# Decoder layer on one core: four feed-forward parts as long passes ahead of a jump, and one copy moved from VectorE to ScalarE

## The diff under test

ScalarE copies the turned features 0, 1, 2, 4, 6 and on, and VectorE 3, 5, 7 and on, where ScalarE had the even and VectorE the odd ones; the counts that TensorE waits for follow. The four feed-forward parts ahead of the branch are computed in one pass of 128 columns of weights each, where they had four passes of 32 columns. The constant AHEAD is 4, as the number was that it stands for.

```diff
-            turned=4 * G, turn_s=2 * G, turn_v=2 * G, gmat=G, g_ready=G,
+            turned=4 * G, turn_s=2 * G + 1, turn_v=2 * G - 1, gmat=G, g_ready=G,
...
+        def turned_by_scalar(n):
+            return n == 1 or n % 2 == 0
+
         def after_turned(eng, n, b):
-            after(eng, "turn_s", (n + 1) // 2, b)
-            if n >= 2:
-                after(eng, "turn_v", n // 2, b)
+            by_scalar = sum(turned_by_scalar(i) for i in range(n))
+            after(eng, "turn_s", by_scalar, b)
+            if n > by_scalar:
+                after(eng, "turn_v", n - by_scalar, b)
...
             def front_turned(b):                      # ScalarE
-                for n, (w, g, half) in list(enumerate(TURNS))[0::2]:
+                for n, (w, g, half) in enumerate(TURNS):
+                    if not turned_by_scalar(n):
+                        continue
...
             def front_turned(b, half):                # VectorE
-                for n, (w, g, _) in list(enumerate(TURNS))[half * 2 * G + 1:(half + 1) * 2 * G:2]:
+                for n, (w, g, _) in list(enumerate(TURNS))[half * 2 * G:(half + 1) * 2 * G]:
+                    if turned_by_scalar(n):
+                        continue
...
-                hidden_part(b, s, hidden_place(s // 2), 4)
+                hidden_part(b, s, hidden_place(s // 2), 4 if s >= len(hidden_slots(0)) else 1)
...
+        AHEAD = 4
...
-                        x_weigh(t - 2, range(4, PT))
+                        x_weigh(t - 2, range(AHEAD, PT))
...
-                    x_weigh(t - 1, range(4) if t == T - 2 else range(PT))
+                    x_weigh(t - 1, range(AHEAD) if t == T - 2 else range(PT))
```

## The computation

```python
x = x + attn(layernorm(x))    # weights softmax(-arccosh(1 + 2 |q-k|^2 / ((1-|q|^2)(1-|k|^2))))
x = x + xattn(layernorm(x), ctx)          # softmax(q k / 8) v, 16 heads of 64
# feed-forward, on h = layernorm(x):
top1 = argmax(mean(h, axis=1) @ Wr + br)  # one of 8 experts per sequence
x = x + relu(h @ W1[top1] + b1[top1]) @ W2[top1] + b2[top1]
```

## Baseline

| | before |
|---|---|
| median of 3 runs | 1399.27 us (1398.98 to 1400.58) |
| profiled execution, its own time | 1400.48 us |
| its span in the profile | 1398.6 us |
| TensorE matmul busy | 1345.8 us (96%) |
| VectorE busy | 1029.0 us (74%) |
| ScalarE busy | 864.0 us (62%) |
| GpSimd busy | 617.8 us (44%) |
| TensorE in the chain that ended last | 84% |
| "issue" in the chain that ended last | 5% |

### Its profile

One profiled execution on the slowest core, in us unless ns is written; L12 is line 12 of the kernel. 1 busy time (PEld: TensorE's weight loads), 2 busy tenths in 40 slices (PEclk: granted clock), 3 DMA queues, 4 the chain that ended last, 5 costly groups with the idle time before them and its releaser, 6 DMA issues.

```text
span 1398.6 us, 23927 instructions
## 1 busy us (share of the span) xinstructions
PE 1345.8 (96%) x9744; PEld 682.8 (49%) x9744; DVE 1029.0 (74%) x1576; ACT 864.0 (62%) x900; POOL 617.8 (44%) x334
## 2 busy tenths in 40 slices
PE   7999999899999999999999999999999999999979
PEld 5672222487732233377652233368772233358737
DVE  1568999778758888777867878877868788967721
ACT  4539998633458888832448888842438888853310
POOL 1118898400148778600128867810107876930010
PEclk9999999999999999999999999999999999999989
DMA  6830000000300000010030000010040000000010
GB/s 172 270 124 1 2 1 1 2 0 1 128 12 1 2 1 16 2 46 1 6 133 1 1 2 16 2 47 0 1 138 2 1 1 16 1 17 1 1 64 30
DMA packets 38554, 44.24 MB, mean 32 GB/s; under 512 B 5633, under 2 KB 35545, under 8 KB 38425
## 3 DMA queue, kind: packets, MB, share of 16 engines
q1 hardware_dynamic: 38425, 42.48, 9.3%
HBM read 28.18 MB, written 14.29 MB: 30 GB/s over the span
## 4 chain that ended last, share of the span: by engine, by line
PE 84%; ACT 5%; issue 5%; DVE 4%; POOL 2%; DMA 0%; ACTq 0%; SPq 0%; DVEq 0%
PE PS L1301 16%; PE PS L1316 13%; PE PS L1388 10%; PE PS L1425 10%; PE PS L1269 8%; PE PS L1242 8%; PE PS L1180 4%; PE PS L1411 2%; PE PS L1312 2%; ACT arena_t L532 2%; PE PS L1329 2%; PE PS L1224 2%; ACT arena_t L540 2%; PE PS L1209 1%; PE PS L1095 1%
## 5 line engine op out<-in xcount | busy, mean ns | idle before, releaser
L416 POOL TENSOR_TENSOR arena_t<-arena_t 128x1024 f32<-128x1024 f32 x256 | 556.3, 2177 | 306.1 <-DVE arena_t L891 303.5
L540 ACT ACTIVATE arena_t<-arena_t 128x2048 f32<-128x2048 f32 x256 | 487.9, 1909 | 1.3 <-POOL arena_t L416 0.6
L891 DVE TENSOR_SCALAR arena_t<-PS 128x1024 f32<-128x1024 f32 x256 | 311.0, 1215 | 18.7 <-PE PS L1301 18.6
L1301 PE MATMUL PS<-kq 18*128 18x512 f32 x2048 | 292.6, 640 | 22.5 <-ACT arena_t L532 12.6
L532 ACT ACTIVATE arena_t<-PS 128x512 f32<-128x512 f32 (+1 forms) x256 | 181.0, 707 | 133.7 <-PE PS L1301 129.6
L1316 PE MATMUL PS<-arena_t,v_aug 128*32 128x512 f32 x2048 | 253.5, 599 | 2.8 <-ACT arena_t L540 2.8
L889 DVE TENSOR_SCALAR arena_t<-PS 128x512 f32<-128x512 f32 x192 | 131.8, 686 | 95.6 <-PE PS L1301 94.3
L1301 PEld LDWEIGHTS PS<-kq 18*128 18x128 f32 x2048 | 80.7, 183 | 210.6 <-issue 117.5
L392 POOL MEMSET arena_a<- 128x3328 f32 (+1 forms) x8 | 14.7, 1834 | 306.1 <-PE PS L1425 253.3
L1425 PE MATMUL PS<-arena_m,arena_a 128*128 128x256 f32 (+1 forms) x640 | 144.8, 380 | 0.4
L1388 PE MATMUL PS<-arena_m,x_xT 128*128 128x308 f32 x512 | 141.4, 424 | 2.5 <-DVE arena_t L957 2.5
(11 more groups left out here) (118 smaller groups left out, 1240.8 us busy)
## 6 DMA issues: line engine op xcount, KB each, us to landing
arena_m<-m_cols_dram SPq DMA_DIRECT2D x4, 1232.0 KB
arena_m<-n_rows_dram SPq DMA_DIRECT2D x4, 1152.0 KB
arena_w<-in_L_ffn_W_dram SPq DMA_DIRECT2D x4, 1024.0 KB, 8.9
arena_w<-in_L_ffn_W_dram SPq DMA_DIRECT2D x4, 896.0 KB, 5.1
m_cols_dram<-kq SPq DMA_DIRECT2D x4, 616.0 KB, 6.3
n_rows_dram<-kq SPq DMA_DIRECT2D x8, 308.0 KB
m_cols_dram<-arena_t SPq DMA_DIRECT2D x4, 616.0 KB, 6.6
n_rows_dram<-arena_t SPq DMA_DIRECT2D x8, 308.0 KB
```

Of the source, the lines that this page charges most:

```text
L416: pool.tensor_tensor(zt, zt, zt, ALU.mult).then_inc(sem["z_sq_pair"], 1)
L540: act.activation(root[:, q % NBUF, :], root[:, q % NBUF, :], ACT.Sqrt, bias=-1.0).then_inc(sem["rooted"], 1)
L891: dve.tensor_scalar(root[:, q % NBUF, 2 * QW:4 * QW], PS[:, pair_bank(q):pair_bank(q) + 2, :].rearrange("p j q -> p (j q)"), 0.0, 1.0, ALU ...
L1301: mm = pe.matmul(PS[:, bank, :], kT[j * S:j * S + NF, g, kt * P:(kt + 1) * P], qT[j * S:j * S + NF, g, qh * QW:(qh + 1) * QW], start=True, ...
```

## Forecast, written ahead of the run

TensorE, busy for 96% of the span, was taken as the bound. Turns 2.0, long passes 0.3 and jump gaps 2.7 us sum to 5.0 us saved; predicted 1394.6 us, range 1392.6 to 1397.6 us.

## On the chip

Run time stayed within half a per cent, down by 0.46%.

The changed kernel takes 1392.96 us (median of 18 runs) against 1399.12 us for the kernel before (18 runs): a ratio of 0.9954, 95% interval 0.9943 to 0.9965. That is 6.2 us less, with 4.9 to 8.0 us from the interval.

What follows compares the result with a forecast made beforehand.

Steps and rivals of the forecast that it cites:

- records that last longer cover the jump: At the branch behind four feed-forward parts: longer queued records outlast the sequencer's jump, saving 0.9 of about 1.2 us, three times.
- The rival that the jump waits until all queued work is done: At the same branch: the jump needs an empty queue, leaving only 2.3 us, near 1397 us; no separate chance given.
- The jump term: At the branch in three batches: 2.7 us from shorter issue gaps plus 0.3 us from the long passes themselves.
- The turns were taken as four waits of 0.50 us: Where features are turned, once per batch: TensorE's wait for VectorE's copy of the second turn goes, 2.0 us in all.
- TensorE running slow behind a gap: Behind the jumps: gaps grow to 1.99 us and TensorE then runs slow, about 1404.5 us; chance of slower 0.04.

## Afterwards

### Why the prediction held in time, and where its terms were off

The main cause of the gain is the jump. With four feed-forward parts as four passes of 32 columns ahead of the branch, TensorE stood still for 1.0 to 1.4 us behind them in three batches; with one pass of 128 columns each it doesn't stand still at all, and from the first part to the scores behind the jump the three batches went from 5.02, 4.77 and 4.65 us to 3.63 us. The long passes alone bring the kernel from 1399.09 to 1394.40 us (ratio 0.9963), most of the 6.2 us of the whole change (ratio 0.9954). The order of these passes moves the gap with the same instructions: last in line, the long ones hide it, and the short ones leave 1.7 us and more.

- **That records that last longer cover the jump** was forecast from the gap of 1.99 us behind quick records in the first batch, and the runs bear out the direction. With the long passes only in the last two parts the gap was 0 to 0.19 us; with the same instructions the other way round, the passes of 32 columns last, it was 1.70 to 2.08 us and the kernel took 1402.14 us (one run of each). The rival that the jump waits until all queued work is done, by which the gap would stand however long the records last, falls with the gap of 0. The size isn't explained: with short passes throughout, the turns moved as well, the same last records left only 0.79 to 1.28 us. The Trainium skill, "TensorE: Matmul & The Clock Gate", in the section on the array's sub-arrays, gives TensorE's queue a depth of 64; by that the 20 matmul records and as many weight loads of either order would all fit in the queue at the jump and the order wouldn't matter. Here it did (3.77 against 5.77 us from the first part to the scores in batch two), which speaks for fewer records that count; how many, no run shows.
- **The jump term was too small.** It took 0.9 us of a gap of about 1.2 us and 0.1 us for the passes themselves, three times: 3.0 us. The three stretches shrank by 1.39, 1.14 and 1.02 us, 3.55 us in all: the whole gap went. The passes themselves gave nothing that the rows show, 3.70 us for the eight records against 3.64 us for the 32.
- **The turns were taken as four waits of 0.50 us, 2.0 us in all, each coming off the end.** The size was too small for the stretch, which shrank by 0.68 to 0.69 us a batch, about 2.75 us in all: 20 transposes that follow each other at 0.11 us take 2.19 us, and the next one started 2.85 us after the first of them, 0.66 us late. The profile's row gives 0.50 us of idle time because it counts from the end of the last record. The Trainium skill, "Perfetto Trace Analysis", in the section on the per-instruction lifecycle, says that TensorE's end in the profile is estimated from the size of the instruction. That fits this trace: the row ends at 2.35 us, 0.16 us behind those 2.19 us, and that is the difference. In time the turns are worth less than their stretch: moved alone, they took 1399.09 to 1398.54 us, a ratio of 0.9992 (0.9983 to 1.0000), so about 1.1 us and 2.4 us at most. The forecast 2.0 us lies within that, the whole 2.75 us doesn't. Part of it was lost at the first batch's jump, where the gap was 2.41 to 2.55 us in the four traced kernels with the copy moved (the changed one and three variants) and 1.72 to 1.99 us in the two without: some 0.5 us, which leaves 2.25 us. Why that gap grew is open.
- **TensorE running slow behind a gap** was in the prediction only as the way to a slower kernel. That way is real: with the passes of 32 columns last, gaps of 1.70 to 2.08 us and a slow stretch behind each of them made 1402.14 us. It also stood in the profiled execution of the kernel before: behind the second batch's jump the granted clock averaged 0.72 over six microseconds and 16 records took 3.76 us in place of 1.92 us, 1.9 us lost beyond the gap itself, and in the changed kernel the clock there was 1.00. But over whole executions the granted clock averaged 0.993 at the median of both kernels (17 executions before, 18 after) and 0.991 in that profiled one, so how much of the timed gain it makes is open. The long passes alone won 5.2 us (3.4 to 7.0) where their three gaps make 3.55 us, and that interval holds both readings.

So 5.0 us were forecast by the sum (1394.3 us; the prediction names 1394.6 us) and 6.2 us (4.9 to 8.0) measured, near the fast end of its range. The jump is worth more than its term, and the turns' stretch is longer than theirs though not all of it shows in the time. The traced parts make 2.75 + 3.55 - 0.42 us (the longer first gap) = 5.9 us, so the slow stretch isn't needed to explain the time.

### What to carry to other kernels

Ahead of a branch, put last the work that runs in few long records: here the same work in many quick passes side by side left TensorE idle at the jump for 0.8 to 2.1 us. Look at what follows such a gap too, since the granted clock can fall behind it and cost more than the gap. Measure a stretch from start to start when an idle time of TensorE is small, and test a wait taken away by time, not only by its row.

### What was not expected of the hardware

- The order of the same instructions ahead of a jump moved the stretch up to the scores behind it by 2.0 us in batch two (3.77 against 5.77 us; 1.8 and 1.9 us in the other two), more than the 1.3 us by which the last four records differ.
- After gaps of 1.70 to 2.08 us in batches two to four the granted clock fell each time (0.72 over the six microseconds behind, some 1.65 us lost in each of the three batches); after one of 1.37 us it fell, after 0.79, 0.97, 1.01, 1.13 and 1.28 us it did not. At the first batch's jump it fell in five of six traced kernels (the kernel before, the changed one and four variants), after gaps of 1.72, 1.99, 2.45, 2.49 and 2.55 us (0.72 each time), and stayed at 1.00 in the changed kernel after 2.41 us, so the length of the gap alone doesn't decide it.
- Four passes of 32 columns side by side and one of 128 columns take the same time here: 3.64 us for 32 records and 3.70 us for 8 records of the same four parts. The 0.11 us a record of the former are a mean: they start four at a time, some 0.43 us apart.
